# Attention scores of two heads as two 64-row tiles of the TensorE array, in a token-mix, attention and expert kernel

**Trace summary.** The page is one execution under the profiler, slowest core; times in us unless marked ns, Lnnn a source line. Parts: engine busy times, 40 slices in busy tenths (PEclk is TensorE's granted clock), DMA queues, the critical chain, the costliest instruction groups (busy, mean ns, idle before and its releaser), DMA issues.

```text
span 1491.8 us, 30730 instructions
## 1 busy us (share of the span) xinstructions
PE 1185.8 (79%) x10327; PEld 845.3 (57%) x10328; DVE 814.9 (55%) x1561; ACT 634.3 (43%) x1052; POOL 533.9 (36%) x481
## 2 busy tenths in 40 slices
PE   3418587757698788977697149999999999999997
PEld 3215333335243454334233038999989999899996
DVE  5683756636255472566532415455454544558776
ACT  1207476525477566775674022332323233232331
POOL 7999999862002020011102222222222222034332
PEclk9759898879899799998898569999999999999999
DMA  5225344444000200001003631111111111134342
GB/s 179 71 68 173 113 137 146 142 99 30 1 29 1 73 29 1 30 1 44 1 29 88 223 117 50 51 42 49 49 48 51 46 52 43 43 107 130 109 131 88
DMA packets 64882, 108.64 MB, mean 73 GB/s; under 512 B 14968, under 2 KB 39104, under 8 KB 64672
## 3 DMA queue, kind: packets, MB, share of 16 engines
q1 hardware_dynamic: 46864, 57.30, 13.1%
q0 software_dynamic: 17936, 50.25, 11.2%
HBM read 71.97 MB, written 35.55 MB: 72 GB/s over the span
## 4 chain that ended last, share of the span: by engine, by line
PE 64%; DVE 18%; ACT 6%; issue 5%; DMA 4%; another core or an unknown queue 2%; SPq 1%; POOL 1%; ACTq 0%; DVEq 0%; POOLq 0%
PE ps L1372 19%; PE ps L1387 19%; PE ps L1298 7%; PE ps L1284 6%; ACT wts L734 3%; PE ps L1212 2%; PE ps L1224 2%; PE ps L1351 2%; DMA work<-txt 2%; PE ps L1228 2%; PE ps L1234 1%; PE ps L1249 1%; PE ps L1287 1%; DVE work L852 1%
## 5 line engine op out<-in xcount | busy, mean ns | idle before, releaser
L763 ACT ACTIVATE work<-ps,bfc_t 128x256 f32<-128x256 f32 x440 | 184.3, 470 | 404.2 <-PE ps L1372 404.2
L734 ACT ACTIVATE wts<-ps 128x1024 f32<-128x1024 f32 (+3 forms) x384 | 291.6, 812 | 90.1 <-PE ps L1287 52.1
L1372 PE MATMUL ps<-work,wts 128*128 128x256 f16 x2640 | 298.9, 274 | 0.0
L1387 PE MATMUL ps<-wts,work 128*128 (+1 forms) x2640 | 297.0, 273 | 0.0
L1372 PEld LDWEIGHTS ps<-work,wts 128*128 (+1 forms) x2640 | 259.2, 98 | 31.0 <-issue 0.2
L1387 PEld LDWEIGHTS ps<-wts,work 128*128 128x128 f16 x2640 | 256.1, 98 | 28.7
L1284 PE MATMUL ps<-wts 128*128 128x512 f16 (+3 forms) x768 | 202.8, 351 | 59.6 <-ACT wts L734 47.3
L1284 PEld LDWEIGHTS ps<-wts 128*128 128x128 f16 x768 | 73.2, 103 | 187.1 <-ACT wts L734 139.7
L1298 PE MATMUL ps<-wts 128*32 128x512 f32 (+3 forms) x1536 | 175.8, 529 | 3.8 <-issue 3.8
L1102 DVE COPY work<-ps 128x1024 f16<-128x1024 f16 x55 | 38.0, 692 | 224.0 <-PE ps L1351 188.2
L610 POOL COPY scat_idx<-posi 128x8 int32 x8 | 4.0, 504 | 430.7 <-DVEq L1001 430.7
(11 more groups left out here) (178 smaller groups left out, 1330.0 us busy)
## 6 DMA issues: line engine op xcount, KB each, us to landing
wl_d<-split POOLq DMA_DIRECT2D x48, 256.0 KB, 2.7
wts<-wl_d SPq DMA_DIRECT2D x24, 512.0 KB, 11.2
ys_d<-stage SPq DMA_DIRECT2D x39, 256.0 KB, 2.0
work<-x SPq DMA_DIRECT2D x16, 512.0 KB, 4.9
stage<-L_ffn_Wfc POOLq DMA_DIRECT2D x16, 512.0 KB, 4.6
stage<-L_ffn_Wproj POOLq DMA_DIRECT2D x16, 512.0 KB, 4.7
fs_d<-wts SPq DMA_DIRECT2D x8, 512.0 KB
h_d<-work SPq DMA_DIRECT2D x8, 512.0 KB
```

Source lines behind the costliest of these rows:

```text
L734: act.activation(pbuf[:, u % 4, :, 0:w], ps[:, 2 * (u % 2):2 * (u % 2) + 2, 0:w], ACT.Exp, scale=HD ** -0.5).then_inc(e_done, 1)
L763: ins = act.activation(G32[:, j, :], ps[:, v, a * TS:(a + 1) * TS], ACT.Gelu_apprx_tanh, bias=bfc_t[:, bass.ds(e * FJ + j, 1)], scale=1.0 ...
L1372: ins = pe.matmul(ps[:, v, a * TS:(a + 1) * TS], wts[:, bass.ds(w0 + (wpart * PART + o), P)], XT[:, s, 2 * xpart + c, :], start=n == 0, st ...
L1387: ins = pe.matmul(ps[:, 4 + s, h * D:(h + 1) * D], g[:, s, j, h * P:(h + 1) * P], wts[:, bass.ds(w0 + (2 + wpart) * PART + j * D, D)], sta ...
```

**Old kernel.**

| | us |
|---|---|
| the profiled execution, span | 1491.8 |
| its TensorE busy | 1185.8 (79%) |
| its VectorE busy | 814.9 (55%) |
| its ScalarE busy | 634.3 (43%) |
| its GpSimd busy | 533.9 (36%) |
| timed runs | 1471.94, 1490.44, 1503.63 |

**Reference program.**

```python
q, k = (rms_norm(q), rms_norm(k))
...
kr = jnp.repeat(k, rep, axis=2)            # rep = 4
vr = jnp.repeat(v, rep, axis=2)
scores = jnp.einsum('bqhd,bkhd->bhqk', q, kr) * scale
scores = jnp.where(causal[None, None], scores, jnp.asarray(-jnp.inf, scores.dtype))
probs = jax.nn.softmax(scores, axis=-1)
y = jnp.einsum('bhqk,bkhd->bqhd', probs, vr).reshape(bsz, seqlen, dim)
```

**Change tried.** The keys lie once in a tile of 128 partitions, in the upper and in the lower 64 rows alike; the part of the memory that the second copy took is left unused, so that everything else stays where it was. The two score matmuls of a pair contract over 64 rows each and are placed at row 0 and at row 64 of the array. On the diagonal the two score matmuls come first and the two mask matmuls behind them. Keys are copied out of PSUM by one instruction of 128 partitions in place of two of 64. GpSimd's first preset (zeros in 128x8192 float16) is gone, and the counts of presets that others wait for are one lower.

```diff
-    kT = carve(2 * NKV * S * 2).rearrange("p (a g s) -> p a g s", a=2, g=NKV)
+    kT = carve(NKV * S * 2).rearrange("p (g s) -> p g s", g=NKV)
+    carve(NKV * S * 2)
...
     def copy_keys(copy, n, half, src):
-        cols = slice(half * 512, half * 512 + 512)
-        copy(kT[0:64, 0, 2 * n:2 * n + 2, cols], src[0:64])
-        return copy(kT[64:128, 1, 2 * n:2 * n + 2, cols], src[64:128])
+        return copy(kT[:, 2 * n:2 * n + 2, half * 512:half * 512 + 512], src)
...
-        pool.memset(kT, 0.0).then_inc(zeroed, 1)
...
                     diagonal = j >= 4 * qc
+                    dst = [ps[:, 2 * (u % 2) + a, :] for a in range(2)]
                     for a in range(2):
-                        dst = ps[:, 2 * (u % 2) + a, :]
-                        ins = pe.matmul(dst[:, 0:w], kT[:, a, g, j * P:(j + 1) * P],
-                                        qT[:, 2 * g + u % 2, q0:q0 + w], start=True, stop=not diagonal)
-                        if diagonal:
-                            ins = pe.matmul(dst[:, 0:P], identh[:], mask[:], start=False, stop=True)
+                        rows = slice(64 * a, 64 * a + 64)
+                        ins = pe.matmul(dst[a][:, 0:w], kT[rows, g, j * P:(j + 1) * P],
+                                        qT[rows, 2 * g + u % 2, q0:q0 + w], start=True, stop=not diagonal,
+                                        tile_position=(64 * a, 0))
+                    if diagonal:
+                        for a in range(2):
+                            ins = pe.matmul(dst[a][:, 0:P], identh[:], mask[:], start=False, stop=True)
                     ins.then_inc(s_ps, 1)
```

More of the change, by code:

```diff
@@ L566, in _ @@
         pool.memset(zeros, 0).then_inc(zeroed, 1)
-        pool.wait_ge(zeroed, 6)
+        pool.wait_ge(zeroed, 5)
         pool.memset(vx[:, :, :, HD:HD + 1], 1.0).then_inc(zeroed, 1)
@@ L675, in _ @@
     def _(act):
-        act.wait_ge(zeroed, 7)
+        act.wait_ge(zeroed, 6)
         act.wait_ge(slot0, 16)
@@ L1189, in turn_ternary @@
             pe.wait_ge(prep, PREP_ALL)
-            pe.wait_ge(zeroed, 7)
+            pe.wait_ge(zeroed, 6)
         fills = Fills()
```

**Outcome.** Change in run time: +0.75%.

The changed kernel took 1483.7 us in the median (1470.73 to 1492.68, 20 runs), the kernel before 1483.4 us (1462.95 to 1503.63, 20 runs beside them). The means of all these runs are 1484.1 and 1481.5 us. The ratio to the kernel before is 1.0075, with a 95% interval of 1.005 to 1.0101. Ratios leave out runs over 1.5% above the fastest of their kernel, here 8 of the 20 of the kernel before and none of the changed one, beside the experiments 7 and then 13 of 29, so that the kernel before counts as 1473 us here and as 1483 to 1484 us there, and ratios of different groups must not be subtracted. The profiled executions are single ones: span 1491.8 us before, 1480.4 us after. Read them for where time goes, not for the verdict.

A forecast was written before the change was run, and what follows sets the result against it. The prediction took TensorE and ScalarE as nearly tied in the attention, from about 110 to 800 us. Gains of 20 + 6 less 6 turned 1490 into 1470 us, range 1448 to 1492.

The forecast's parts named there:

- the two tiles run side by side: Attention scores: a pair's two 64-row tiles run in parallel, as the value matmuls' column tiles do; a plain step loses 0.43 us of TensorE.
- 20 us of gain, worked out from an unmasked step: Attention score matmuls: an estimated 90 us on the chain, half is 45, not all comes back; 20 us counted.
- the 0.17 us named as the limit that ScalarE sets: Plain attention steps: idle ScalarE between the exponentials, the most such a step can gain before ScalarE binds.
- GpSimd's preset: nothing: GpSimd's removed preset: lies ahead of weight work that isn't on the chain, so no gain.
- The clock term: Attention, 690 us: TensorE with more idle time may be granted less clock, a few per cent partly on the path; 6 us lost.
- The key copies: Attention halves: keys copied in one instruction save 1.0 us at each of eight halves, of which 6 us counted.
- The side to which it could turn: Attention: shorter score work drops the clock; a third of 192 steps at 2.6 us gives about 1500 us; slower by over 2%: 0.06.

**Why the prediction of 1470 us was wrong.**

The forecast was 20 us from faster score matmuls and 6 from single key copies, less 6 for a lower clock, so 1470 us from 1490. Measured was no gain: 1483.7 us against 1483.4 in medians, and a ratio of 1.0075 [1.005, 1.0101].

**The main cause** is that the tiles gained far less than the 20 us forecast, and that the removed preset, put at nothing, cost about 9 us. Masked steps, two of three, pay for every change between 64-row tiles and the full array: over the steps that can be compared the unmasked ones gained 10.7 us and the masked ones lost 8. With the preset alone put back the changed kernel took 1474.9 us in place of 1483.7. That is the gain over the kernel before (1487.4 us beside it, a ratio of 0.9942 [0.9908, 0.9976]) that the change itself didn't show.

**That the two tiles run side by side held.** The two 64x512 matmuls of a pair started 3 ns apart in the median, and the score line's busy time fell from 202.8 to 131.9 us. The Trainium skill, "TensorEngine Tiling (Array Packing)", Key Properties, says that different tiles can execute in parallel; the traces agree.

**The step that failed first: 20 us of gain, worked out from an unmasked step.** Only 64 of 192 steps are unmasked. They did gain, 0.18 us in the median against the 0.17 us named as the limit that ScalarE sets, and 10.7 us in all. That these agree is in part luck: the 0.17 us were idle time of ScalarE ahead of a masked step, ended by a mask matmul, and not of an unmasked one. With the tiles in the unmasked steps alone the kernel took 1482.2 us beside 1487.4 for the kernel before, a ratio of 0.9939 [0.9889, 0.999]. The 128 masked steps were put down as gaining too. They lost: 0.11 us at 256 columns and 0.21 at 128, about 8 us in the steps that can be compared (those of 256 and 128 columns 5.7 of it), so the net was 2 us. A 256-column unit saves 0.107 us of columns and pays about 0.1 us for each change. A masked unit goes from two 64-row tiles to a mask over the full array and back. Between a tiled pair of 256 columns and its mask lay 0.22 us where 0.12 lay with full rows, and as much again on the way back. With full-row matmuls in the changed layout and order, where a score is the sum of two heads' scores but the work is the same, all steps were back at their old lengths, so it is the change of tile size. The Trainium skill, "TensorEngine Tiling (Array Packing)", Key Properties, says that changing the tiling mode, not just the tile, drains TensorE; the 0.1 us at each change agrees. The diff showed it: its mask matmuls kept 128 rows.

Over the whole kernel the tiles were worth more than the steps show: with the text load held ahead of the scatters, 1479.5 us with them and 1489.6 with full rows. Of these 10 us the traces show 1.4 in the last two sequences and 5.1 in the first two, in waits that are not explained.

**The second step that failed: "GpSimd's preset: nothing".** The 6.9 us were off the chain, but they set when GpSimd was done with the weights (316.1 us with them, 307.6 without) and began its backlog of scatters of 4-byte rows. The second sequence's text load then had them ahead of it. Behind them it took 15.2 us (issued 0.9 us after the first scatter) and 19.1 us (13.9 us after), ahead of them 3.8. The Trainium skill, "DMA: Bandwidth & Descriptors", Specifications, names 512 bytes as the least transfer for line rate; the 4-byte rows fit that, but no run changed their size. Holding the scatters until the text had landed cut that step from 26.1 to 9.2 us in the changed kernel and from 23.4 to 10.8 in the kernel before; the kernel before went from 1493.1 to 1477.0 us in the median and its spread from 41 to 14 us. The changed kernel kept little of it, 1479.5 us and a ratio of 0.9972 [0.9934, 1.001], since a wait of 13 us without a known releaser appeared 60 us later.

So the load behind the scatters costs time in both kernels, but it can't be all that the preset's removal cost. In four of five traces with the preset in place and nothing held, the load was behind the scatters all the same. And with it ahead of them in both, the kernel without the preset and without tiles still took 12.5 us more than the kernel before (1489.6 against 1477.0), in their traces half of it in the first sequence, before that load, and half in the second. These two differ in the key copies and the order of the masks too; the order left all classes of steps at their lengths. With the preset back the second half of the first sequence was also shorter, 103.5 us against 111.9. VectorE's work is stretched there while GpSimd computes: a cast that takes 0.69 us later took 2.58 in the changed kernel, and 2.02 with the preset back. How much of the time this makes was not isolated, so why the preset's removal costs time stays open.

**The clock term** had the right sign: in the last two sequences the granted clock went from 0.91 to 0.89. What it cost was not measured. **The key copies** left 8 instructions of 1.0 us off ScalarE and 8 of 0.7 us off VectorE; their own part in the time was not measured.

**The side to which it could turn** was named as a clock at the lower level in many steps. That did not happen. The size was near the named 1500 us only in the run with tiles in the masked steps alone, 1518.8 us and 1.0229 [1.0174, 1.0285], where about 9 us are the steps themselves and the rest are single waits, not explained one by one.

What remains open: the waits of ScalarE and VectorE near 380 us without a releaser, and how the 9 to 13 us that came with the preset's removal divide between these waits and VectorE beside GpSimd. A net size of the tiles alone, free of the waits, is best read in the last two sequences: 307.5 to 309.1 us without and 303.1 to 306.4 with them and the single copies, so 1 to 6 us of 308; with full rows and the single copies it was 306.5.

**What to carry to other kernels.**

Cost a tile change from every kind of step, weighted by how often it runs: where a step mixes 64-row tiles with full-array matmuls, price each change of size (about 0.1 us here) before counting what the tiles save. Work off the chain can be a timer: when it goes, look for what that engine issues and computes next, and what will now lie behind or beside it. One trace of a kernel whose runs spread can't show which of two orders a change brings; read several. Where runs of one kernel spread over 2% on one core, look for two transfers that race, and take net effects from stretches in which they play no part.

**What the runs showed of the hardware beyond that.**

Weights for a full-array matmul behind another full-array one were loaded while it ran: score and mask matmuls started 0.12 us apart at 256 columns. Behind 64-row tiles the same mask waited 0.1 us longer. A 512 KB text load took 3.8 us ahead of the scatters, and 14.3 to 23.7 us in the five traces in which it was issued behind the first of eight scatters of 128 rows of 4 bytes, which together write 4 KB.
